# Splitting GpSimd's large SBUF operations into pieces in an attention and mixture-of-experts kernel

### What is the reference?

```python
def _xattn(x, y, ...):
    q, k, v = heads(x @ wq + bq), heads(y @ wk + bk), heads(y @ wv + bv)
    attn = softmax(q @ k.T / sqrt(8))
    return (attn @ v) @ wo + bo
def _moe(x, ...):
    topk_scores, topk_idx = top_k(x @ router_w.T + router_bias, 2)
    combine = scatter(softmax(topk_scores), topk_idx)
    hidden = silu(x @ gate_proj) * (x @ up_proj)        # for each expert
    out = sum over experts of combine * (hidden @ down_proj)
    return out + (silu(x @ sh_gate.T) * (x @ sh_up.T)) @ sh_down.T
x = x + _xattn(layernorm(x), ctx)
x = x + _moe(layernorm(x))
```

### What does the change do?

The subtraction that makes `wg_lo` (128 partitions by 1152 elements), and that for `wu_lo`, become nine of 128 elements each. The bias addition of a batch (512 elements) becomes four of 128. TensorE's gate and up steps of batch 0 wait for the piece of their own unit. The first writes to the `hid` and `hid_u` buffers now wait for all nine pieces. The step lists of all engines were made anew, and the banks with them; GpSimd's is shown whole, and of the others the stretch around the first batch.

```diff
 PE_ORDER = """
-            sq0@1 sq0@4 sq0@5 place_q1@0 place_q1@2 sq0@3 sq0@1 place_q1@4 sq1@5 sq1@2 place_q1@3
-            sq1@4 sq1@3 sq1@2 max0@5 sq1@4 sq1@1 sq1@0 sq1@3 sq1@2 sq1@4 sq1@1 sq1@0 sq1@3 sq1@2
+            sq0@0 sq0@2 sq0@1 place_q1@4 sq0@5 sq0@3 place_q1@0 place_q1@2 sq1@1 place_q1@4 sq1@3
+            sq1@2 sq1@4 max0@1 sq1@0 sq1@3 sq1@5 sq1@2 sq1@4 sq1@0 sq1@3 sq1@5 sq1@2 sq1@4 st0@1
...
 DVE_ORDER = """
-            moments0 norm0 moments1 k0 k1 v2 k2 k3 v1 q0 v3 v0 norm1 sq0*9 q1 sq0*7 sq1*2 place_max0
-            sq1*14 moments2 place_max1 moments3 norm2 split_router0 norm3 den0 q2 q3 att0 wo0
+            moments0 norm0 moments1 k0 k1 v0 k2 norm1 q0 v3 k3 v2 v1 sq0*9 q1 sq0*7 sq1 place_max0
+            sq1*14 moments2 sq1 split_router0 place_max1 moments3 norm2 norm3 q2 den0 q3 sq2*3 att0
...
 POOL_ORDER = """
-            place0 root0 place1 place2 place3 root1 k_bd1 k_bd2 k_bd0*4 k_bd1 x_bo1 x_bo0 k_bd1*2
-            k_bd3 k_bd2 k_bd3 k_bd2*2 split_gate0 split_up0 k_bd3*2 root2 root3 x_bo2 x_bo3 midroot0
-            midroot1 midroot2 midroot3
+            place0 root0 place1 place2 place3 root1 k_bd0*3 x_bo0*2 k_bd0 k_bd1*2 x_bo1*4 k_bd1*2
+            k_bd3*4 k_bd2*4 x_bo0 split_gate0*8 split_up0 x_bo0 split_up0*8 root2 split_gate0 root3
+            x_bo2*4 x_bo3*4 midroot0 midroot1 midroot2 midroot3
             """
...
-                    nc.gpsimd.tensor_tensor(x_sb[:, b], x_sb[:, b], bo_sb[:].unsqueeze(1).to_broadcast([P, T, D]),
-                                            ALU.add).then_inc(x_bo_ready, 1)
+                    nc.gpsimd.tensor_tensor(x_sb[:, b, part], x_sb[:, b, part], bo_sb[:], ALU.add)\
+                        .then_inc(x_bo_ready, 1)
                 elif kind == "split_gate":
                     pool.wait_ge(gate_hi_ready, 1)
-                    nc.gpsimd.tensor_tensor(wg_lo[:], wg_f, wg_hi[:].bitcast(F32), ALU.subtract)\
+                    nc.gpsimd.tensor_tensor(wg_lo[:, part], wg_f[:, part], wg_hi[:, part].bitcast(F32), ALU.subtract)\
                         .then_inc(gate_lo_ready, 1)
                 elif kind == "split_up":
                     pool.wait_ge(up_hi_ready, 1)
-                    nc.gpsimd.tensor_tensor(wu_lo[:], wu_f, wu_hi[:].bitcast(F32), ALU.subtract)\
+                    nc.gpsimd.tensor_tensor(wu_lo[:, part], wu_f[:, part], wu_hi[:, part].bitcast(F32), ALU.subtract)\
                         .then_inc(up_lo_ready, 1)
...
-                    dve.wait_ge(x_bo_ready, POOL_N["x_bo", b, 0])
+                    dve.wait_ge(x_bo_ready, POOL_N["x_bo", b, T - 1])
...
                     if u >= NS:
                         dve.wait_ge(hid_ready, u - NS + 1)
+                    else:
+                        dve.wait_ge(up_lo_ready, NU)
...
                     if u >= NS:
                         dve.wait_ge(down_done, u - NS + 1)
+                    else:
+                        dve.wait_ge(gate_lo_ready, NU)
...
-                    pe.wait_ge(gate_lo_ready, 1)
+                    if b == 0:
+                        pe.wait_ge(gate_lo_ready, POOL_N["split_gate", 0, part])
...
-                    pe.wait_ge(up_lo_ready, 1)
+                    if b == 0:
+                        pe.wait_ge(up_lo_ready, POOL_N["split_up", 0, part])
```

More of the change, by code:

```diff
@@ L20 @@
 PE_ORDER = """
-            v2@0 k0@1 k1@2 xt0@3 k2@4 k3@5 q0@3 v1@2 v3@4 v0@5 place_q0@3 place_q0@2 place_q0@4
-            sq0@3 place_q0@5 sq0@2 sq0@4 xt1@0 sq0@3 sq0@5 sq0@2 sq0@1 sq0@4 q1@0 sq0@5 sq0@2 sq0@3
-            sq0@1 sq0@4 sq0@5 place_q1@0 place_q1@2 sq0@3 sq0@1 place_q1@4 sq1@5 sq1@2 place_q1@3
-            sq1@4 sq1@3 sq1@2 max0@5 sq1@4 sq1@1 sq1@0 sq1@3 sq1@2 sq1@4 sq1@1 sq1@0 sq1@3 sq1@2
-            st0@5 st0@4 st0@1 sq1@0 st0@5 st0@3 st0@4 st0@2 st0@1 st0@0 weigh0@5 st0@2 st0@1 st0@4
@@ L26 @@
[L26 to L43, removed]
+            v0@0 k0@1 k1@2 xt0@3 k2@4 k3@1 q0@2 v3@0 v1@4 v2@3 place_q0@2 place_q0@5 place_q0@0
@@ new lines @@
+            sq0@2 place_q0@1 sq0@5 xt1@3 sq0@4 sq0@1 sq0@2 sq0@5 sq0@0 q1@4 sq0@2 sq0@1 sq0@5 sq0@3
+            sq0@0 sq0@2 sq0@1 place_q1@4 sq0@5 sq0@3 place_q1@0 place_q1@2 sq1@1 place_q1@4 sq1@3
+            sq1@2 sq1@4 max0@1 sq1@0 sq1@3 sq1@5 sq1@2 sq1@4 sq1@0 sq1@3 sq1@5 sq1@2 sq1@4 st0@1
+            st0@0 st0@3 sq1@5 sq1@1 st0@2 st0@0 st0@4 st0@3 st0@5 weigh0@2 st0@3 st0@5 st0@1 st0@4
+            max1@0 weigh0 xt2@4 weigh0 xt3@0 q2@4 st1@2 st1@0 st1@1 q3@5 den0@2 place_q2@0
+            place_q2@1 place_q2@4 sq2@0 inv0@2 sq2@1 st1@5 sq2@4 st1@0 st1@3 st1@1 st1@2 place_q2@5
@@ new lines @@
+            wo0@0 weigh1@3 sq2@2 sq2@5 st1@1 sq2@4 st1@0 weigh1 st1@0 st1@4 sq2@1 sq2@5 x2t0@2
+            place_q3@0 place_q3@4 place_q3@5 place_q3@0 router0@4 gate0@5 sq2@0 sq2@2 sq2@1 weigh1
+            up0@0 sq3@1 sq3@2 gate0@5 down0 den1@2 up0@1 sq3@3 sq3@0 gate0@5 sq3@2 comb0@4 up0@1
+            sq2@3 sq2@0 gate0@4 sq2@2 sq2@1 up0@5 sq3@4 sq3@0 gate0@2 sq3@1 sq3@3 up0@5 sq3@2 sq3@0
+            gate0@4 sq3@3 sq3@1 up0@2 sq2@4 sq3@3 gate0@0 inv1@1 down0 up0@5 down0 gate0@1 sq3@4
+            wo1@2 max2@1 down0 up0@5 down0 gate0@0 st2@1 up0@5 st2@0 st2@4 down0 x2t1@2 st2@3 st2@5
@@ new lines @@
+            st2@0 st2@1 down0 weigh2@3 st2@1 st2@0 st2@2 gate1@5 st2@1 up1@0 st2@2 weigh2 down0
+            router1@0 down0 weigh2 gate1@0 down1 den2@3 comb1@2 up1@1 sq3@0 gate1@5 inv2@1 up1@2
+            max3@5 gate1@1 wo2@0 up1@2 gate1@3 st3@5 up1@1 st3@3 gate1@0 st3@4 up1@2 down1 gate1@4
+            x2t2@1 down1 up1@0 down1 router2@1 down1 gate1@0 st3@4 st3@2 up1@3 st3@1 gate1@0 down1
+            weigh3@4 up1@2 st3@0 st3@3 gate2@5 st3@2 up2@1 down1 weigh3 gate2@5 st3@1 up2@2 st3@5
+            gate2@3 st3@0 up2@2 down1 gate2@0 weigh3 comb2@2 up2@0 den3@4 gate2@2 down1 inv3@4 up2@2
@@ L44 @@
+            down2 gate2@4 wo3@0 up2@3 gate2@4 up2@5 gate2@4 down2 up2@2 down2 x2t3@3 gate2@4 down2
+            up2@5 router3@3 gate3@2 down2 up3@4 down2 gate3@3 down2 up3@5 comb3@2 gate3@0 down2
+            up3@4 down2 gate3@5 up3@4 down3 gate3@5 up3@4 down3 gate3@5 down3 up3@4 gate3@5 down3
+            up3@4 down3 gate3@5 up3@4 gate3@5 down3 up3@4 down3*3
             """
 ACT_ORDER = """
-            ctx_rep1 ctx_rep2 ctx_rep0 ctx_rep3 k0 k1 xt0 k2 k3 q0 place_q0*4 xt1 q1 split_gate0
-            split_up0 place_q1*4 max0 st0*12 max1 xt2 den_copy0 st1 xt3 st1 q2 q3 inv0 st1*3
@@ L48 @@
[L48 to L52, removed]
+            ctx_rep0 ctx_rep2 ctx_rep1 ctx_rep3 k0 k1 xt0 k2 k3 q0 place_q0*4 xt1 q1 split_up0
@@ L53 @@
+            split_gate0 place_q1*4 max0 st0*12 max1 xt2 den_copy0 xt3 q2 st1*3 q3 place_q2*3 inv0
+            st1*4 place_q2 st1*5 x2t0 place_q3*4 silu0 gap_exp0 den_copy1 silu0*2 comb0 silu0*4 inv1
+            silu0 max2 silu0 st2*7 x2t1 st2*3 silu1 st2*2 gap_exp1 den_copy2 silu1 comb1 silu1 inv2
+            max3 silu1*2 st3*3 silu1 x2t2 silu1*2 st3 gap_exp2 st3 silu1 st3*4 silu2*2 st3*3 silu2*2
+            den_copy3 comb2 silu2 inv3 silu2*3 x2t3 silu2 silu3 gap_exp3 silu3 comb3 silu3*7
             """
@@ L54 @@
 DVE_ORDER = """
-            moments0 norm0 moments1 k0 k1 v2 k2 k3 v1 q0 v3 v0 norm1 sq0*9 q1 sq0*7 sq1*2 place_max0
-            sq1*14 moments2 place_max1 moments3 norm2 split_router0 norm3 den0 q2 q3 att0 wo0
-            midnorm0 sq2*2 x2t0 route0 sq3 sq2 hid0 sq3 combine0 hid_u0*2 den1 sq2*2 hid_u0 att1
-            sq2*7 hid0 sq2*2 hid0 sq2*2 hid_u0 place_max2 hid_u0 hid0*2 hid_u0 wo1 hid_u0 sq3 hid0
-            midnorm1 hid0 hid_u0 hid0*2 x2t1 store0 hid1 route1 combine1 sq3*2 hid_u1 sq3*4 hid_u1
@@ new lines @@
+            sq1*14 moments2 sq1 split_router0 place_max1 moments3 norm2 norm3 q2 den0 q3 sq2*3 att0
+            wo0 sq2*3 midnorm0 sq2*2 x2t0 route0 sq2*3 hid0 sq3*2 combine0 den1 hid_u0 sq3*3 hid_u0
+            sq2*4 hid_u0 sq3*8 hid0 sq3 hid_u0 hid0 att1 hid_u0 sq2 hid0 place_max2 hid_u0 hid0 wo1
+            hid_u0 sq3 hid0 midnorm1 hid_u0 hid0*3 x2t1 hid1 route1 store0 combine1 den2 hid_u1 sq3
+            place_max3 att2 hid_u1 wo2 hid1 hid_u1 hid1 midnorm2 hid_u1 hid1*2 hid_u1 x2t2 hid_u1
@@ L65 @@
+            route2 hid1 hid_u1 hid1 combine2 hid1 hid_u1 hid1 hid2 hid_u2*3 den3 store1 att3 wo3
+            hid2 hid_u2 hid2 midnorm3 hid_u2 hid2*2 hid_u2 x2t3 hid_u2 hid2 route3 hid2 hid_u2 hid2
+            combine3 hid2 hid3 hid_u3*2 store2 hid_u3 hid3 hid_u3 hid3*2 hid_u3 hid3 hid_u3 hid3
+            hid_u3 hid3*2 hid_u3 hid3 store3
             """
 POOL_ORDER = """
-            place0 root0 place1 place2 place3 root1 k_bd1 k_bd2 k_bd0*4 k_bd1 x_bo1 x_bo0 k_bd1*2
-            k_bd3 k_bd2 k_bd3 k_bd2*2 split_gate0 split_up0 k_bd3*2 root2 root3 x_bo2 x_bo3 midroot0
@@ L69 @@
-            midroot1 midroot2 midroot3
+            place0 root0 place1 place2 place3 root1 k_bd0*3 x_bo0*2 k_bd0 k_bd1*2 x_bo1*4 k_bd1*2
+            k_bd3*4 k_bd2*4 x_bo0 split_gate0*8 split_up0 x_bo0 split_up0*8 root2 split_gate0 root3
+            x_bo2*4 x_bo3*4 midroot0 midroot1 midroot2 midroot3
```

(2 more changed lines are left out.)

### What did one profiled run look like?

One profiled execution on the slowest core, in us unless ns is written; L12 is line 12 of the kernel. 1 busy time (PEld: TensorE's weight loads), 2 busy tenths in 40 slices (PEclk: granted clock), 3 DMA queues, 4 the chain that ended last, 5 costly groups with the idle time before them and its releaser, 6 DMA issues.

```text
span 186.6 us, 3261 instructions
## 1 busy us (share of the span) xinstructions
PE 175.4 (94%) x1064; PEld 129.9 (70%) x1064; DVE 127.3 (68%) x374; ACT 101.1 (54%) x168; POOL 35.1 (19%) x57
## 2 busy tenths in 40 slices
PE   7999918999999999999999999999999989998993
PEld 7876508544647578898845789885667779886863
DVE  3599999943644869988361999844516799853563
ACT  2445915897959953268929231895954237312120
POOL 3798993252020000020000002000000300000000
PEclk9999995899999999999999999999999999999999
DMA  6996000000000005910010690000010791049701
GB/s 161 263 223 157 5 0 0 0 0 2 4 0 0 0 11 189 235 31 0 11 45 11 203 227 20 2 5 0 4 56 7 216 206 31 2 129 217 167 4 56
DMA packets 16144, 13.52 MB, mean 72 GB/s; under 512 B 5488, under 2 KB 11856, under 8 KB 16128
## 3 DMA queue, kind: packets, MB, share of 16 engines
q1 hardware_dynamic: 15472, 12.76, 27.3%
q10 hardware_dynamic: 656, 0.56, 1.1%
HBM read 12.13 MB, written 1.18 MB: 71 GB/s over the span
## 4 chain that ended last, share of the span: by engine, by line
PE 75%; DVE 11%; DMA 7%; SPq 2%; issue 1%; ACTq 1%; POOLq 1%; POOL 0%; ACT 0%; DVEq 0%
PE bank L887 14%; PE bank L822 12%; PE bank L743 8%; PE bank L806 7%; PE bank L744 7%; PE bank L745 7%; PE bank L739 5%; DMA spread<-weights 5%; PE bank L793 4%; DVE neg_max L637 4%; DMA wv_sb<-in_wv 2%; PE bank L838 2%; SPq L379 2%; PE bank L776 1%; DVE max_st L649 1%; DVE xn L564 1%
## 5 line engine op out<-in xcount | busy, mean ns | idle before, releaser
L537 ACT ACTIVATE silu<-bank 128x512 f32<-128x512 f32 x36 | 21.5, 598 | 41.2 <-PE bank L745 40.7
L887 PEld LDWEIGHTS bank<-wd_sb,hid 128*128 128x128 f32 x288 | 37.0, 191 | 5.4 <-DVE hid L718 2.1
L887 PE MATMUL bank<-wd_sb,hid 128*128 128x128 f32 x288 | 37.9, 276 | 1.3 <-DVE hid L718 1.3
L703 DVE TENSOR_TENSOR hid_u<-bank,silu 128x512 f32<-128x512 f32 (+1 forms) x33 | 22.0, 668 | 13.4 <-PE bank L745 11.8
L499 ACT ACTIVATE probs<-bank 102x512 f32<-102x512 f32 (+1 forms) x48 | 25.1, 608 | 9.1 <-PE bank L806 7.5
L637 DVE TENSOR_REDUCE neg_max<-bank 128x4 f32<-128x308 f32 x64 | 26.2, 467 | 5.5 <-PE bank L793 5.4
L718 DVE TENSOR_TENSOR hid<-spread,hid_u 128x512 f32<-128x512 f32 (+1 forms) x33 | 21.6, 667 | 4.8 <-DMA spread<-weights 3.4
L402 POOL TENSOR_SCALAR var_eps<-mean_var 128x4 f32<-128x4 f32 x8 | 2.3, 291 | 106.8 <-DVE mean_var L556 106.7
L793 PE MATMUL bank<-k_bd,q_st 128*128 128x308 f32 x64 | 17.5, 366 | 0.5 <-ACT q_st L454 0.5
L743 PE MATMUL bank<-x2t_hi,wg_hi 128*128 128x512 f32 x36 | 16.7, 463 | 0.1
L743 PE MATMUL bank<-x2t_hi,wu_hi 128*128 128x512 f32 x36 | 16.5, 458 | 0.0
(11 more groups left out here) (95 smaller groups left out, 275.4 us busy)
## 6 DMA issues: line engine op xcount, KB each, us to landing
spread<-weights SPq DMA_DIRECT2D x8, 512.0 KB, 7.5
spread<-weights SPq DMA_DIRECT2D x16, 128.0 KB, 2.9
spread<-weights SPq DMA_DIRECT2D x8, 256.0 KB, 4.1
x_sb<-in_x SPq DMA_DIRECT2D x3, 256.0 KB, 5.1
out_y<-x_sb SPq DMA_DIRECT2D x3, 256.0 KB, 2.3
hid<-in_gate SPq DMA_DIRECT2D x1, 512.0 KB, 5.3
hid_u<-in_up SPq DMA_DIRECT2D x1, 512.0 KB, 4.4
wd_sb<-in_down SPq DMA_DIRECT2D x1, 512.0 KB, 4.2
```

The lines of the kernel that those rows point to most:

```text
L537: nc.scalar.activation(silu[:, u % NS], bank("gate", b, part)[:], ACT.Silu).then_inc(silu_done, 1)
L703: nc.vector.tensor_tensor(hid_u[:, u % NS, tok], bank("up", b, part + 1)[:, tok], silu[:, u % NS, tok], ALU.mult).then_inc(hid_u_done, 1)
L887: ins = nc.tensor.matmul(acc_of(b, t)[:, t * D:(t + 1) * D], hid[:, u % NS, t * P:(t + 1) * P], wd_sb[:, part], start=(part == 0 and first ...
```

### How long did it take before?

| what | us |
|---|---|
| median of 3 runs | 189.18 (187.73 to 189.28) |
| the profiled execution's own time | 188.48 |
| its span | 186.6 |
| TensorE busy, and share of the span | 175.4, 94% |
| VectorE busy | 127.3, 68% |
| ScalarE busy | 101.1, 54% |
| GpSimd busy | 35.1, 19% |
| mean granted clock of TensorE | 0.982 of full speed |

### What was expected?

Bound, where the change acts, by the short path from batch 0's row maxima to TensorE. 189.2 less 3.6 (idle time) less 1.4 (half clock) gives 184.2 us, range 181.0 to 188.0.

### Faster or slower?

Slower: a run takes 3.2% more time than it did.

| | before | after |
|---|---|---|
| median, us | 188.45 (186.99 to 189.28, 4 runs) | 194.52 (192.79 to 197.31, 4 runs) |
| ratio | | 1.0325, 95% interval 1.0271 to 1.0378 |
| mean granted clock of the profiled execution | 0.982 | 0.965 |

The kernel got slower by 3.3%. The profiled execution of the changed kernel is the longest of its four (197.31 us, span 195.5), and the ratio leaves it out.

A forecast was written before the change was run, and what follows sets the result against it.

The forecast's parts named there:

- TensorE waits for this copy, and the clock falls with it: At batch 0's row maxima: TensorE idle 3.94 us until the second placing copy ends, then granted clock 0.50 for several microseconds.
- 3.6 for the idle time: TensorE's idle time before batch 0's maxima: 4.4 us saved on VectorE's two copies, less about 0.8 of waiting that stays.
- 1.4 for the clock: TensorE's half-clock stretch after the idle time: most of it goes, of which 1.4 us is counted as gain.
- let in between two of them: VectorE's two placing copies seem held while one GpSimd instruction over SBUF runs, then let in before the next.
- each of the two copies waits for one piece at most: Batch 0's placing copies: each waits for one piece, about 0.35 us, or one key product; saves 4.4 us on VectorE.
- The strongest other side named in the prediction: New TensorE and VectorE orders around batches 2 and 3 open 5 to 7 us of waits: 191 us; slower by over 1%: 0.06.
- GpSimd's pieces: Each subtraction piece takes say 0.35 us; GpSimd gets about 1 us more work, when nobody waits before the first gate product.

### Why was the prediction wrong?

**The cause of the outcome.** The forecast was 184.2 us and the kernel took 194.5, beside 188.45 before. VectorE's copy that places batch 0's row maxima was shut out by GpSimd for 9.84 us, through the running operation and 21 more, until GpSimd's unbroken row ended. Before it was 2.30 us. TensorE stood idle for it 9.1 us, not 3.9; that is 5.2 us more, beside the 6.1 us between the medians. Two further kernels with this copy held had the same wait of 9.1 us, in executions of 194.4 and 194.8 us. Holding the last 23 operations of GpSimd's row back until the maxima were placed, in the changed kernel, made the copy 0.18 us and took the kernel from 194.5 to 188.4 us, beside 188.1 for the kernel before: the whole loss.

**What held: TensorE waits for this copy, and the clock falls with it.** With nine pieces for each subtraction in the old orders and nothing else, the copies took 0.32 and 0.41 us, TensorE had no wait for them, its granted clock was 1.000 (0.982 before), and the kernel took 183.4 us (0.976 of before, interval 0.969 to 0.983). That is 4.7 us off the 188.1 measured beside it, where the forecast's sum took 5.0 off: 3.6 for the idle time and 1.4 for the clock. So the total was about right for a kernel whose copies are let in. The two terms weren't measured apart. That this kernel's copies met the good outcome in its profiled execution is something that the prediction had no grounds to count on.

**What failed: "let in between two of them", from which "each of the two copies waits for one piece at most".** Two copies of one trace had been let in at the first boundary, and I made a rule of it. It is only one of two outcomes. The alternative, that a waiting copy can lose every boundary and so pay for the whole row, wasn't among the rivals, nor was its price: here GpSimd's row ran from 17.3 to 35.4 us without a break. The range of 181 to 188 held only the good outcome.

**What decides between the two outcomes.** Not the size of GpSimd's operations: with both subtractions whole in the new orders the copy was held 7.94 us, past the ends of both. Not their kind: with pieces first it was held 9.80 us, and with key products first in the old orders it took 0.38. In a bare replay of the two streams, shifting VectorE by 0.08 us turned 0.61 us into 9.66 and the next step turned it back to 0.45. The number of VectorE's operations between the values and the copy didn't matter there: 1, 2 or 8 gave nearly the same picture. So in the replay the timing of VectorE's stream against GpSimd's row mostly decides, in steps under a tenth of a microsecond. The replay shifts the whole stream, so it doesn't say whether the copy's own moment counts or an earlier one. In the kernel this wasn't shown by a shift: moving the copy one reduction later in the changed kernel left it held (9.20 us). All four profiled kernels with the new orders and an unbroken row had this copy held, and all three with the old orders had it let in. That the new orders did it by moving the streams against each other is an inference from the replay.

**What stays open.** The phase within the running operation isn't the whole rule. In the replay a copy 0.13 us into a key product was let in and one 0.14 us into the next was not; all 12 copies that began in that next product were held, and of three that began 0.12 us into the one before it two were let in and one was held. Nor is the outcome fixed for the old orders: with the pieces there, batch 1's copy was held past one boundary, for 1.09 us, until GpSimd's row of products gave way to the inverse root. In two simpler probes, where VectorE issued its operation shortly after waiting for GpSimd and without the long stream of reductions, all 51 operations were let in. What sets the outcome wasn't found. Nor is it traced that single executions escape: two kernels whose profiled copy was held had three executions of 191 to 196 us at a clock of 0.97, and one of 185.6 or 187.5 at full clock. That fits a copy let in by luck, and is an inference.

**The strongest other side named in the prediction**, waits opened by the new orders around batches 2 and 3, is real but not the main thing. With GpSimd held back the kernel still took 188.4 us, 5 more than the pieces in the old orders, or 3.5 by its two shortest executions. The traces of those two kernels differ by 3.2 us in span. TensorE there waited 1.64 us for normalised tiles of batch 2, whose inverse root stood behind the pieces in GpSimd's list (input ready at 31.4 us, root begun at 35.5), and ran at a clock of 0.50 from 40 to 42 us behind that wait. Part of this is the experiment's own doing, as it holds GpSimd back 1.2 us.

**GpSimd's pieces** cost more than forecast, 0.41 us apart and not 0.35; 18 of them make 7.4 us where the two whole ones made 5.2, so 2.2 us more work and not about 1. In the old orders no wait of TensorE was for them.

### What carries over to other kernels?

Where one small VectorE operation over SBUF is on the critical path, give GpSimd a real break there: let it wait for that operation, which made the copy 0.18 us here (the wait together with the pieces in the old orders wasn't tried). Cutting GpSimd's work into small operations isn't a break. The pieces helped by 2.4% in the old orders; with the new orders the copy paid for the whole row and the kernel lost 3.3%; and in the replay a shift of 0.08 us picked which. A probe that meets only the good case proves little: sweep the offset, and read the maximum beside the median for such operations.

### What did the runs show of the hardware?

A copy of VectorE that meets GpSimd in SBUF either waited for the end of the running GpSimd operation (0.2 to 0.7 us here, 2.3 to 2.6 behind 1152 elements) or for the end of GpSimd's row of such operations (7.9 to 9.8 us in the kernels, 8.9 to 9.8 in the replay, and 1.0 to 1.1 us for two copies that met the last two or three operations of a row). Reductions from PSUM kept their pace of 0.39 us beside the same GpSimd row.

The Trainium skill, "SBUF — State Buffer", section "Who interferes with whom", has VectorE and GpSimd share a pair of ports. By it, VectorE contends there in a two-port mode, which casts can enter and reductions can't; whichever issues first has the pair for its whole instruction, and the other fully blocks. The traces agree that the copy blocks (9.84 us) and that PSUM reductions don't (0.39 us). For how long they differ from it: the copy stayed blocked not through one GpSimd instruction but through 22, and the measurement decides.
